# A state-space loop of eight units instead of two, with its jump, y stores and row loads rearranged

## The edit

The loop body holds eight units, with four written out on either side. On TensorE the input product moves from the head of the step to its end and one half further ahead. `yev` has two buffers with a counter each; the y store is issued behind the row loads. The counters of the row loads exist once for even and once for odd units. `z_abs` takes the place of `z_exp` and `delta`, so ScalarE waits for the readers of the latter.

```diff
+LOOP, EDGE = 8, 4
...
-            static(0)
-            static(1)
-            with eng.Fori(1, G // 2 - 2) as i:
-                for j in range(2):
-                    emit(*((layer, i * 2 + (j + d)) if d is not None else j for d in (0, None, -1, 1, 2, 3)))
-            for k in range(G - 4, G):
+            for k in range(EDGE):
+                static(k)
+            with eng.Fori(0, (G - 2 * EDGE) // LOOP) as i:
+                for j in range(LOOP):
+                    emit(*((layer, i * LOOP + (EDGE + j + d)) if d is not None else j % 2
+                           for d in (0, None, -1, 1, 2, 3)))
+            for k in range(G - EDGE, G):
                 static(k)
...
             def store_parts(g, par):
-                a_loads, u_loads, split = count(g, 64, 0), count(g, 112, 0), count(g, 4, 4)
+                a_loads, u_loads, split = count(g, 32, -32 * par), count(g, 56, -56 * par), count(g, 4, 4)
                 if positive(a_loads):
-                    sp.wait_ge(s["a_in"], a_loads)
+                    sp.wait_ge(s[f"a_in{par}"], a_loads)
...
                 if positive(u_loads):
-                    sp.wait_ge(s["b_in"], u_loads)
-                    sp.wait_ge(s["u_in"], u_loads)
+                    sp.wait_ge(s[f"b_in{par}"], u_loads)
+                    sp.wait_ge(s[f"u_in{par}"], u_loads)
...
                     load_a(n1, 1 - par)
+                    load_ub(n1, 1 - par)
                 if before is not None:
-                    store_y(before)
-                if n1 is not None:
-                    load_ub(n1, 1 - par)
+                    store_y(before, 1 - par)
...
             def emit(g, par, before, n1, n2, n3):
                 for i in range(HALVES):
-                    to, j = ahead(g, n1, i, 1)
-                    if to is not None:
-                        inputs(to, par if to is g else 1 - par, j)
                     to, j = ahead(g, n1, i, 2)
                     if to is not None:
                         decays(to, par if to is g else 1 - par, j)
...
                         outputs(before, 1 - par, BLOCKS - 1)
+                    to, j = ahead(g, n1, i, 2)
+                    if to is not None:
+                        inputs(to, par if to is g else 1 - par, j)
...
-            def evac(g, half):
+            def evac(g, par, half):
                 act.wait_ge(s["mixed"], count(g, BLOCKS, 3 * half + 3))
-                if half == 0 and positive(count(g, 256, 0)):
-                    act.wait_ge(s["y_out"], count(g, 256, 0))
+                if half == 0 and positive(count(g, 128, -128 * par)):
+                    act.wait_ge(s[f"y_out{par}"], count(g, 128, -128 * par))
```

More of the change, by code:

```diff
@@ L86, in ssm_stage @@
         "delta", "u_made", "xp_made", "d_split", "b_split", "u_split", "d_out", "b_out", "u_out", "d_rep", "b_rep", "u_rep",
-        "a_in", "u_in", "b_in", "mix_done", "dx_full", "a_full", "carry_done", "exp_done", "scan_done",
-        "mixed", "evac_done", "y_out")}
+        "a_in0", "a_in1", "u_in0", "u_in1", "b_in0", "b_in1", "mix_done", "dx_full", "a_full", "carry_done", "exp_done", "scan_done",
+        "mixed", "evac_done", "y_out0", "y_out1")}
     outer, ctx = ctx, ExitStack()
@@ L199, in ssm_stage @@
     z_pos = sb("z_pos", [128, UNIT])
-    z_exp = sb("z_exp", [128, UNIT])
-    delta = sb("delta", [128, UNIT])
     u = sb("u", [128, 2, SECT])
@@ L206, in ssm_stage @@
     rest_u = sb("rest_u", [SECT, 2, 128])
-    yev = sb("yev", [128, BLOCKS, 2, D])
+    yev = [sb(f"yev{i}", [128, BLOCKS, 2, D]) for i in range(2)]
     def count(g, per, c):
@@ L262, in load_x @@
                     sp.wait_ge(s["xt_made"], made)
-                sp.wait_ge(s["y_out"], count(below, 256, 512))
+                for b in range(2):
+                    sp.wait_ge(s[f"y_out{b}"], count(below, 128, 256))
                 sp.wait_ge(s["xd_out"], count(below, 16, 32))
@@ L313, in load_a @@
                     sp.dma_start(rhs_a[par][KROWS * k:KROWS * (k + 1), k, :, :].rearrange("r c t -> r (c t)"),
-                                 src[:, QUADS * UNIT * k:QUADS * UNIT * (k + 1)]).then_inc(s["a_in"], 16)
+                                 src[:, QUADS * UNIT * k:QUADS * UNIT * (k + 1)]).then_inc(s[f"a_in{par}"], 16)
             def load_ub(g, par):
@@ L326, in load_ub @@
                         sp.dma_start(lhs_b[par][rows, :, :, :, :].rearrange("r c q s m -> r (c q s m)"),
-                                     b_dram[par, :, at].rearrange("r t s m -> r (t s m)")).then_inc(s["b_in"], 16)
+                                     b_dram[par, :, at].rearrange("r t s m -> r (t s m)")).then_inc(s[f"b_in{par}"], 16)
                         sp.dma_start(rhs_u[par][rows, t, :, :, :, :].rearrange("r c q s e -> r (c q s e)"),
-                                     u_dram[par, :, at].rearrange("r t s e -> r (t s e)")).then_inc(s["u_in"], 16)
+                                     u_dram[par, :, at].rearrange("r t s e -> r (t s e)")).then_inc(s[f"u_in{par}"], 16)
                     else:
@@ L332, in load_ub @@
                         sp.dma_start(lhs_b[par][rows, :, 0, :, :].rearrange("r c s m -> r c (s m)"),
-                                     b_dram[par, :, at].rearrange("r t s m -> r t (s m)")).then_inc(s["b_in"], 16)
+                                     b_dram[par, :, at].rearrange("r t s m -> r t (s m)")).then_inc(s[f"b_in{par}"], 16)
                         sp.dma_start(rhs_u[par][rows, t, :, 0, :, :].rearrange("r c s e -> r c (s e)"),
-                                     u_dram[par, :, at].rearrange("r t s e -> r t (s e)")).then_inc(s["u_in"], 16)
+                                     u_dram[par, :, at].rearrange("r t s e -> r t (s e)")).then_inc(s[f"u_in{par}"], 16)
             def store_xd(g):
@@ L340, in store_xd, with store_y @@
                 sp.dma_start(dst, xd[:]).then_inc(s["xd_out"], 16)
-            def store_y(g):
+            def store_y(g, par):
                 layer, k = g
@@ L353, in store_y @@
                             sp.dma_start(dst[b, token + 2 * r0:token + 2 * MIX - 1:2],
-                                         yev[lane + r0:lane + MIX, :, h, :]).then_inc(s["y_out"], 16)
+                                         yev[par][lane + r0:lane + MIX, :, h, :]).then_inc(s[f"y_out{par}"], 16)
             def emit(g, par, before, n1, n2, n3):
@@ L377, in _ @@
             last = units(sp, emit)
-            store_y(last)
-            sp.wait_ge(s["y_out"], count(last, 256, 256))
+            store_y(last, 1)
+            for b in range(2):
+                sp.wait_ge(s[f"y_out{b}"], count(last, 128, 128))
             sp.wait_ge(s["xd_out"], count(last, 16, 16))
@@ L434, in inputs @@
                 if i == 0:
-                    pe.wait_ge(s["b_in"], count(g, 112, 112))
-                    pe.wait_ge(s["u_in"], count(g, 112, 112))
+                    pe.wait_ge(s[f"b_in{par}"], count(g, 56, 112 - 56 * par))
+                    pe.wait_ge(s[f"u_in{par}"], count(g, 56, 112 - 56 * par))
                 if positive(count(g, HALVES, i - 1)):
@@ L454, in decays @@
                 if i == 0:
-                    pe.wait_ge(s["a_in"], count(g, 64, 64))
+                    pe.wait_ge(s[f"a_in{par}"], count(g, 32, 64 - 32 * par))
                 for m in range(2):
@@ L502, in _ @@
             decays((0, 0), 0, 1)
+            inputs((0, 0), 0, 1)
             last = units(pe, emit)
@@ L522, in compact @@
                     if positive(count(g, 1, 0)):
-                        act.wait_ge(s["delta"], count(g, 1, 0))
+                        act.wait_ge(s["u_made"], count(g, 3, 0))
+                        act.wait_ge(s["d_split"], count(g, 4, 0))
                     a(z_abs[:], psM[:, 0:UNIT], ACT.Abs, bias=b).then_inc(s["z_abs"], 1)
@@ L526, in compact @@
                     act.wait_ge(s["z_abs"], count(g, 3, 1))
-                    a(z_exp[:], z_abs[:], ACT.Exp, scale=-1.0).then_inc(s["z_abs"], 1)
+                    a(z_abs[:], z_abs[:], ACT.Exp, scale=-1.0).then_inc(s["z_abs"], 1)
                     act.wait_ge(s["z_abs"], count(g, 3, 2))
-                    a(z_exp[:], z_exp[:], ACT.Ln, bias=1.0).then_inc(s["z_abs"], 1)
+                    a(z_abs[:], z_abs[:], ACT.Ln, bias=1.0).then_inc(s["z_abs"], 1)
                 if i == 6:
@@ L570, in decay @@
                       psA[m][:, 0:EB * RUN].rearrange("p (e t) -> p e t", t=RUN), ACT.Exp).then_inc(s["exp_done"], 1)
-            def evac(g, half):
+            def evac(g, par, half):
                 act.wait_ge(s["mixed"], count(g, BLOCKS, 3 * half + 3))
-                if half == 0 and positive(count(g, 256, 0)):
-                    act.wait_ge(s["y_out"], count(g, 256, 0))
-                a(yev[:, 3 * half:3 * half + 3, :, :], psY[:, 0:384].rearrange("p (c e h) -> p c h e", c=3, h=2),
+                if half == 0 and positive(count(g, 128, -128 * par)):
+                    act.wait_ge(s[f"y_out{par}"], count(g, 128, -128 * par))
```

(13 more changed lines are left out.)

## What the kernel has to compute

```python
def _ssm_layer(x, A_log, Dp, W_dbc, W_dt, b_dt):
    A = -jnp.exp(A_log)
    dbc = jnp.einsum('ble,ce->blc', x, W_dbc)
    delta, Bm, Cm = jnp.split(dbc, [DT_RANK, DT_RANK + N_STATE], axis=-1)
    delta = jax.nn.softplus(jnp.einsum('blr,er->ble', delta, W_dt) + b_dt)
    dA = jnp.exp(delta[..., None] * A)
    dBx = (delta * x)[..., None] * Bm[:, :, None, :]
    def combine(c1, c2):
        a1, h1 = c1
        a2, h2 = c2
        return (a1 * a2, h1 * a2 + h2)
    _, hs = jax.lax.associative_scan(combine, (dA, dBx), axis=1)
    y = jnp.einsum('blen,bln->ble', hs, Cm)
    return y + Dp * x
```

## Where the time went without the edit

| | |
|---|---|
| median of 3 executions | 7525.53 us (7510.31 to 7525.84) |
| the profiled execution | 7511.4 us, span 7509.6 us |
| PE (TensorE matmul) | 6627.2 us, 88% of the span |
| DVE (VectorE) | 6514.3 us, 87% |
| ACT (ScalarE) | 4418.1 us, 59% |
| POOL (GpSimd) | 3030.6 us, 40% |
| DMA traffic | 943.69 MB, mean 126 GB/s |

### One profiled run, no edit

The page is one execution under the profiler, slowest core; times in us unless marked ns, Lnnn a source line. Parts: engine busy times, 40 slices in busy tenths (PEclk is TensorE's granted clock), DMA queues, the critical chain, the costliest instruction groups (busy, mean ns, idle before and its releaser), DMA issues. The chain is left out here.

```text
span 7509.6 us, 276807 instructions
## 1 busy us (share of the span) xinstructions
PE 6627.2 (88%) x98656; PEld 5508.2 (73%) x98656; DVE 6514.3 (87%) x3872; ACT 4418.1 (59%) x10804; POOL 3030.6 (40%) x5617
## 2 busy tenths in 40 slices
PE   4999999899999999989989999989989999968887
PEld 4788878788887787878877777777778777743333
DVE  5999999899998899989988888888888888867776
ACT  3666666666666666666666666666666666633333
POOL 4434334343433343333444444444444444413333
PEclk9999999999999999999999999999999999978888
DMA  3555555555554555545555455455455545523332
GB/s 93 133 138 130 133 131 134 134 130 136 130 134 129 134 130 134 133 130 136 137 138 139 133 135 136 135 136 137 132 138 143 135 132 135 135 76 78 78 76 59
DMA packets 797899, 943.69 MB, mean 126 GB/s; under 512 B 417643, under 2 KB 709640, under 8 KB 782688
## 3 DMA queue, kind: packets, MB, share of 16 engines
q1 hardware_dynamic: 797152, 931.87, 47.4%
HBM read 753.65 MB, written 440.03 MB: 159 GB/s over the span
## 5 line engine op out<-in xcount | busy, mean ns | idle before, releaser
L613 DVE TENSOR_TENSOR_SCAN hst<-dec,psD 128x1024 f32<-128x1024 f32 x2688 | 5896.0, 2265 | 708.3 <-ACT psD L562 644.3
L445 PE MATMUL psD<-rhs_u,lhs_b 108*128 108x96 bf16 (+1 forms) x26880 | 2886.0, 295 | 552.3 <-DMA rhs_u<-u_parts_mem 243.9
L445 PEld LDWEIGHTS psD<-rhs_u,lhs_b 108*128 108x128 bf16 (+1 forms) x26880 | 2285.3, 135 | 1103.9 <-issue 603.5
L569 ACT ACTIVATE dec<-psA 128x496 f32<-128x496 f32 x5376 | 2880.2, 589 | 40.9 <-PE psA L461 9.5
L461 PE MATMUL psA<-rhs_a,w_a 72*128 72x124 bf16 x21504 | 1827.2, 228 | 1.5 <-ACT dec L569 1.1
L461 PEld LDWEIGHTS psA<-rhs_a,w_a 72*128 72x128 bf16 x21504 | 1566.1, 110 | 4.7 <-ACT dec L569 3.2
L476 PE MATMUL psY<-hst,mix 128*16 128x128 f32 x43008 | 1508.2, 280 | 2.3 <-DVE hst L613 2.3
L562 ACT ACTIVATE psD<-hst 128x32 f32<-128x32 f32 x2304 | 520.4, 226 | 1483.9 <-PE psD L445 1483.5
L476 PEld LDWEIGHTS psY<-hst,mix 128*16 128x16 f32 x43008 | 1091.4, 96 | 176.7 <-issue 16.1
L655 POOL TENSOR_TENSOR mix<-c_pad,side 128x96 f32<-128x96 f32 x896 | 283.9, 355 | 1091.2 <-PE psY L476 1089.1
L694 POOL TENSOR_TENSOR parts_u<-rest_u,ones 93x256 bf16<-93x256 f32 x224 | 161.5, 721 | 1081.4 <-ACT rest_u L544 1081.4
(11 more groups left out here) (150 smaller groups left out, 4899.8 us busy)
## 6 DMA issues: line engine op xcount, KB each, us to landing
lhs_b<-b_parts_mem SPq DMA_DIRECT2D x1344, 135.0 KB
b_parts_mem<-b_parts_mem SPq DMA_DIRECT2D x448, 288.0 KB, 3.5
rhs_a<-d_parts_mem SPq DMA_DIRECT2D x896, 104.6 KB
rhs_u<-u_parts_mem SPq DMA_DIRECT2D x1344, 67.5 KB
b_parts_mem<-parts_b SPq DMA_DIRECT2D x224, 288.0 KB, 4.1
u_parts_mem<-u_parts_mem SPq DMA_DIRECT2D x448, 144.0 KB, 3.7
d_parts_mem<-d_parts_mem SPq DMA_DIRECT2D x448, 139.5 KB, 3.4
y_mem<-yev SPq DMA_DIRECT2D x3136, 6.0 KB
```

What stands on the lines that cost most here:

```text
L445: ins = mm(out[:, 1 + q:2 + q + PIECES * (T - 1):PIECES, :], lhs_b[par][0:KROWS * T, c, q, sec, :], rhs_u[par][0:KROWS * T, 0:T, c, q, sec ...
L569: a(dec[:, i % 3, m * EB:(m + 1) * EB, 1:SLOTS], psA[m][:, 0:EB * RUN].rearrange("p (e t) -> p e t", t=RUN), ACT.Exp).then_inc(s["exp_done ...
L613: nc.vector.tensor_tensor_scan(hst[:, blk % 3, h * EH:(h + 1) * EH, :].rearrange("p e t -> p (e t)"), dec[:, i % 3, :, :].rearrange("p e t ...
```

## A guess before measuring

VectorE's scans bound the kernel, so only its 708 us of idle could shrink: 150 (jumps), 60 (start and rest) and 90 (late rows) leave 300, about 410 us go. Forecast 7,115 us, 8 in 10 between 7,050 and 7,230.

## Measured

The edit saved 4.0% of the run time.

The changed kernel took 7220.45 us (median of 4, 7217.83 to 7222.67) against 7517.99 us before (now the median of 4): a ratio of 0.9604, 95% interval 0.9587 to 0.9621, or 298 us less. The forecast was 7,115 us with a range of 7,050 to 7,230; the time lies in that range, at its slow end, and the gain was a little under three quarters of the 410 us that were forecast.

A forecast was written before the change was run, and what follows sets the result against it.

The forecast's parts named there:

- That VectorE sets the pace and only its idle can go: State-space stage: VectorE's 2,688 scans, busy 5,896 us, set the pace; the change can only take from 708 us of idle.
- Fewer jumps at about 6 us each, 150 us of idle left: Loop jump: eight units per iteration leave 25 jumps instead of 103, at about 6 us each, 150 us of idle left.
- About 1 us saved at each jump by the input product at the end of the step: TensorE at the loop jump: the jump now stands behind the second product ahead, saving about 1 us more at each.
- SyncE's cycle of 27.7 us per unit in layer 0, broken by the new order: SyncE's queue: y stores behind the loads start these 6.9 us earlier, parity counters drop the landing; cycle 27.7 against 26.2 us.
- The second y buffer and the shared step buffer move little: Buffers of the change: the second y buffer and the shared step buffer were expected to move little; no size given.
- Rows still late in layers 1 and 2, 90 us: Layers 1 and 2: rows still late because their parts are ready later, perhaps 90 us of idle left.
- the 60 us put down for the start and the rest: Start, layer changes and the unlooped units: perhaps 60 us of idle left.
- That SyncE's queue could turn the result round, to about 7,650 us: SyncE: y stores directly ahead of the next part stores could make units 30 us long, about 7,650 us; slower 0.03.

## Afterwards

### Why the prediction was right in direction and short of the mark in size

The forecast was 7,115 us, in a range of 7,050 to 7,230; 7,220 lies inside it.

**The main cause.** Two limits of like size stood side by side, and the change cuts both. One is the fetch of instructions at the loop's jump, during which TensorE issues nothing and VectorE runs out of work. The other is SyncE's DMA queue, in which 16 y stores stood ahead of the row loads, and the next unit's stores waited for those rows to land. The loop of eight alone took 7550 us against 7518 before, no gain at all. The new order of the queue with its counters and its buffers took 7403 us with the old loop, 115 us less. Both together took 7203 us, 315 us less, and with the input product moved to the end of TensorE's step, as the change has it, 7220 us. The two parts alone sum to 83 us; the rest is there only when both are made.

Where this happens is seen by layer, in VectorE's idle between scans per pair of units. In layer 0 it was 4.4 us before, 4.8 with the longer loop alone, 4.7 with the new queue alone, and 1.4 with both: about 3 us on 64 pairs, or 190 us. The idle of layer 0, split into what lies at the jumps (ahead of the seven scans around each) and what lies between them, where the rows are late, shows how each limit comes out when only the other is cut:

| loop | SyncE's queue | jumps | idle at them, us | idle between them, us |
|---|---|---|---|---|
| 2 | old (before) | 60 | 205 | 76 |
| 8 | old | 14 | 119 | 186 |
| 2 | new | 60 | 299 | 1 |
| 8 | new | 14 | 89 | 1 |

That the idle at the 60 jumps rose with the new queue has a cause of its own, told under what stays open.

In layers 1 and 2 the queue does it all: 7.7 and 7.4 us before, 5.3 and 4.8 with the new queue and the old loop, 5.5 and 5.2 with both: about 2.2 us on 48 pairs, or 105 us. There the number of jumps made no difference: with eight jumps in place of 40 the idle stayed as it was. That the cycle through SyncE's queue lasts longest there, whatever the jumps, is read from the trace and not shown by a run.

**That VectorE sets the pace and only its idle can go: right.** The scans were busy 5877 us (5896 before), 19 us less, and the idle ahead of them fell by 273 us; the two make up the 292 us by which the profiled span fell.

**Fewer jumps at about 6 us each, 150 us of idle left: right.** The changed kernel's 22 jumps (25 iterations in three loops) carry about 164 us, 7.5 us each (155 to 174 us, by how many scans around a jump are counted). The forecast took its price from one jump that stalled; it was not aware that before the change only 27 of layer 0's 60 jumps did so, nor that the loop of eight would be worth nothing without the queue. Neither harmed the sum, which counts only the idle that is left.

**About 1 us saved at each jump by the input product at the end of the step: wrong.** With the product back at the head the kernel took 7203 us against 7220, too little apart to count; with a loop of two units it took 7486 against 7722, which is clear of noise. With the product ahead of the jump, the decays and the outputs stand right behind it: TensorE stalled 4.59 us before the decays and again 2.98 us before the outputs, and VectorE idled 6.88 us ahead of the scan that needed the next product. The granted clock was 0.50 (1.2 of 2.4 GHz) for the 7 us around the second stall, against 1.00 up to the first.

**SyncE's cycle of 27.7 us per unit in layer 0, broken by the new order: right.** With the old order and counters put back, the changed kernel took 7573 us, 352 us more; layer 0's idle rose from 1.7 to 4.8 us per pair. Order and counters were not tried apart. The second y buffer and the shared step buffer move little, as was forecast: with the old queue and a loop of eight the kernel took 7573 us with them and with the product at the end of the step, and 7550 us without.

**Rows still late in layers 1 and 2, 90 us: this is the term that was mis-sized.** Between their jumps these layers kept about 206 us of idle (264 us in all, less about 58 at their eight jumps). In the trace it is not rows that are late but tokens: the load of a coming unit's tokens, last in SyncE's queue, holds up a sum on GpSimd and a transposition on TensorE, and the input product stands behind that transposition (3.39 us of wait before it, then 3.74 us on VectorE). These 116 us too many are more than the 105 us by which the kernel missed 7,115; the 60 us put down for the start and the rest came out at the 59 us ahead of the first scan. That the late tokens make this idle was not confirmed by a run. Issuing the token load before the y store did not help: 7300 us, 79 us more, since the y stores then took 11.18 us to issue instead of 6.77 and the rows came late again. What lengthens an issue when token loads follow the row loads at once is not shown; a backlog in the queue would explain it, and it was only argued.

**That SyncE's queue could turn the result round, to about 7,650 us: not what happened.** Its issues fit into the unit: in layer 0 it now waits for GpSimd's parts of u, 234 us in 87 waits between 1,000 and 3,600 us.

**What stays open.** Stall and fetch go together in the traces. Before the change, at 27 of layer 0's 60 jumps two or three packets of instructions arrived around the stall (the trace does not tell for which engine); TensorE's weight loads stood still for 3.4 to 5.6 us, and VectorE idled 6.7 us in the mean. At the other 33 no packet arrived, no stall was over 2.8 us, and VectorE idled 0.7 us. With the same loop and the new queue three packets arrived at every one of the 60 jumps, and VectorE idled 5.0 us at each; the first fetch queue moved 567 packets in layer 0 against 270 before. So the fetches that the old kernel was spared are a reason why the new queue gains nothing in layer 0 with the old loop. An estimate: 33 jumps at 5.0 instead of 0.7 us are some 140 us, by which the new queue alone would have done better than its 115 us. Why they were spared there and not here is not known, and neither is why the same kernel took 7486 us, 83 us more, when the loop of two units started two units later.

A taken jump that stalls until code arrives agrees with the Trainium skill, "Runtime: NRT & Kernel Launch", section "Instruction fetch mechanics": it says that a taken branch whose target is not in the current window of pages has to fetch that page before execution goes on, and that code is fetched in blocks of 16 KiB. The traces agree as far as they show it: in the changed kernel the first fetch queue moved 13.78 MB in 841 packets, 16.4 KB each, and TensorE stood still for 3.2 to 4.6 us at layer 0's jumps, waiting for nothing that the profile shows. What lies in a window no trace shows.

### What to carry to other kernels

Where two causes of idle meet at the same place, undo each by itself before giving either the credit: here the longer loop alone was worth nothing and the new queue alone a third (115 of 315 us). A part tried alone can also change something else, as the new queue did with the fetches at the jumps, so look in the trace at what its time is made of. Count the DMA issues that stand ahead of a load which the next stage waits for; the queue's order is part of the critical path, even when every single issue is short. Moving a load forward in one queue moves something else back, so look at how long the issues behind it then take.

### What was not expected of the hardware

The length of an issue varied with what stood ahead of it. The d stores of layer 1, before the change and after it (ns of one store, least, median and most, 4,200 to 5,400 us):

```profile
L274 SPq DMA_DIRECT2D d_parts_mem<-parts_d x80: 612/2052/4678, 4202.5 to 5393.3; - x80
L275 SPq DMA_DIRECT2D d_parts_mem<-parts_d x82: 607/718/1665, 4206.6 to 5383.5; - x82
```

Two of them took 4.92 us in the median of layer 1 before, where row loads and token loads stand directly ahead of them, and 1.65 us after, where the y stores stand between the row loads and the token loads. In layer 0, whose token load is a single one from the input, they took 1.30 us in both. The 16 y stores of layer 1 took 6.75 us in the median behind the row loads, and 11.06 us in the kernel that issues the token load between the two.

The longer loop body fetched more code in all, although it jumps less often: 841 and 654 packets on the two fetch queues, 19.1 MB, against 695 and 52, 11.8 MB, before. Jumps became fewer but not cheaper: 6.4 us of idle each in layer 0 with eight units (90 us over 14), against 5.0 us with two, both with the new queue and the input product at the head of the step.

After a jump that stalls TensorE, its granted clock fell as well: in the 3 us behind the stall it was 0.50 in the mean at the changed kernel's 14 jumps of layer 0, and 0.50 at the 27 that fetched before the change, against 0.97 at the 33 that fetched nothing.
